# Eight-core transformer pair: linear attention's state sums spread between the value steps, the first MLP's mean squares on TensorE, constant rows of the attention stacks loaded from DRAM

## The diff under test

State sums: that of tile i-1 now stands behind the value step of tile i, and the last of the first segment is a piece of its own. First MLP: the total on GpSimd is gone; behind each block TensorE adds the square's column sums into one PSUM bank with four matmuls of 32 columns of weights by 128 tokens, and VectorE turns the bank once per segment. Every block's square goes to the ring `M.square`, whose slots are freed by those matmuls, and bank 7 leaves the ring of banks. Stacks: the constant rows move behind the 48 rows of parts, the memsets are gone, and four DMAs load 16 rows each (constants or zeros) from a DRAM tensor that has grown from 3 to 32 rows.

```diff
+SHIFT_AT = len(QK_PAIRS) * HD
+QK_REST = QK_AT - SHIFT_AT
...
         for i in range(GRP):
-            yield [("v", s, i)]
-        yield [("state", s, i) for i in range(GRP) if s * GRP + i != NT - 1]
+            yield [("v", s, i)] + [("state", s, i - 1)] * (i > 0)
+        if s * GRP + GRP < NT:
+            yield [("state", s, GRP - 1)]
...
                 if 0 <= m - 2 < BLOCKS:
-                    steps.append(("split", m - 2))
+                    steps += [("split", m - 2), ("mean", m - 2)] + [("mean_turn", (m - 2) // MB)] * ((m - 2) % MB == MB - 1)
...
-        mlp_ring = Ring((4, 7))
+        mlp_ring = Ring((4,))
...
-                elif kind == "inverse":
-                    g, = a
-                    pe.wait_ge("mh_total", mlp_total(g * MB + MB - 1))
-                    out = mlp_take(pe, "inverse", g)
-                    for n in range(GRP):
-                        m = e.matmul(out[:, n:n + 1], M.total[:, g, n * P:(n + 1) * P], const[:, C_MEAN_MLP:C_MEAN_MLP + 1],
-                                     start=True, stop=True, skip_group_check=True)
-                    m.then_inc(signals["mi_sum"], 1)
+                elif kind == "mean":
+                    b, = a
+                    g, hb = divmod(b, MB)
+                    pe.wait_ge("mh_sq_act", b + 1)
+                    if hb == 0:
+                        pe.wait_ge("mi_turn", g)
+                    for j in range(P // HP):
+                        tokens = M.square[:, b % HRING, :].rearrange("p (n j t) -> p n j t", j=P // HP, t=HP)[:, :, j, :]
+                        m = e.matmul(bank[MEAN_BANK][j * HP:(j + 1) * HP, 0:P], const[:, C_MEAN:C_MEAN + HP], tokens, start=hb == 0, stop=hb == MB - 1, skip_group_check=True)
+                    m.then_inc(signals["mh_mean"], 1)
...
-                    if hb == 0:
-                        out = M.total[:, g, :]
-                    else:
-                        act.wait_ge("mh_total", mlp_total(b - HRING) if b >= HRING else 0)
-                        out = M.square[:, b % HRING, :]
-                    e.activation(out, h, ACT.Square).then_inc(signals["mh_sq_act"], 1)
+                    act.wait_ge("mh_mean", b - HRING + 1)
+                    e.activation(M.square[:, b % HRING, :], h, ACT.Square).then_inc(signals["mh_sq_act"], 1)
                 elif kind == "inverse":
                     g, = a
-                    act.wait_ge("mi_sum", g + 1)
-                    sums = bank[mlp_ring.bank("inverse", g)][:, 0:GRP]
-
-                    e.activation(M.root[:, g, :], sums, ACT.Sqrt if g == SEGS - 1 else ACT.Identity, bias=rms_eps[:, :], scale=1.0).then_inc(signals["mi_root"], 1)
+                    act.wait_ge("mi_turn", g + 1)
+
+                    e.activation(M.root[:, g, :], M.msq[:, g, :].rearrange("p (n t) -> p n t", t=HP)[:, :, 0],
+                                 ACT.Sqrt if g == SEGS - 1 else ACT.Identity, bias=rms_eps[:, :], scale=D / MLP).then_inc(signals["mi_root"], 1)
...
+                elif kind == "mean_turn":
+                    g, = a
+                    dve.wait_ge("mh_mean", MB * (g + 1))
+                    e.transpose(M.msq[:, g, :], bank[MEAN_BANK][:, 0:P]).then_inc(signals["mi_turn"], 1)
...
         def mlp_pool(pool):
             e = pool.e
-            for stack in (A.q_stack[:, :, :, :], A.k_stack[:, :, :, :]):
-                e.memset(stack.bitcast(F32), 0.0).then_inc(signals["stack_zero"], 1)
...
-                elif kind == "split":
-                    b, = a
-                    g, hb = divmod(b, MB)
-                    if hb:
-                        pool.wait_ge(*mlp_squared(b))
-                        if hb == 1:
-                            pool.wait_ge(*mlp_squared(b - 1))
-                        else:
-                            pool.wait_ge("mh_total", mlp_total(b - 1))
-                        e.tensor_tensor(M.total[:, g, :], M.total[:, g, :], M.square[:, b % HRING, :], ALU.add).then_inc(signals["mh_total"], 1)
...
-                    at = odd * QK_AT + MROWS + r * HD
+                    at = odd * QK_AT + r * HD
...
-                    pe.wait_ge("mi_root", 1)
+                    pe.wait_ge("sc_bound", 1)
...
-            sp.wait_ge("stack_zero", 2)
             for odd in range(2):
-                e.dma_start(A.k_stack[odd * QK_AT:odd * QK_AT + MROWS].rearrange("c u h t -> c (u h t)"), rows_d).then_inc(signals["rows_in"], 16)
+                rest = slice(odd * QK_AT + SHIFT_AT, (odd + 1) * QK_AT)
+                e.dma_start(A.k_stack[rest].rearrange("c u h t -> c (u h t)"), rows_d[0:QK_REST]).then_inc(signals["rows_in"], 16)
+                e.dma_start(A.q_stack[rest].rearrange("c u h t -> c (u h t)"), rows_d[QK_REST:, 0:NU * 2 * OWN]).then_inc(signals["rows_in"], 16)
...
-        "rows": np.full((MROWS, NU * 2 * S), SHIFT_ONE, np.float16),
+        "rows": np.tile((np.arange(2 * QK_REST)[:, None] < MROWS) * np.float16(SHIFT_ONE), (1, NU * 2 * S)),
```

More of the change, by code:

```diff
@@ L40 @@
 QK_PARTS = 2
-QK_ROWS = MROWS + len(QK_PAIRS) * HD
 QK_AT = 64
+SHIFT_AT = len(QK_PAIRS) * HD
+QK_REST = QK_AT - SHIFT_AT
 QK_BOUND = 2.0 ** 15
@@ L107 @@
     "mx_turn": "two tiles turned", "mx_hi": "their first part", "mx_lo": "their second part", "mh_sum": "products of a hidden block", "mh_gate": "Silu of its gate", "mh_dve": "hidden block",
-    "mh_hi": "its first part", "mh_lo": "its second part", "mh_sq_act": "its square, on ACT", "mh_total": "squares added", "mi_sum": "mean squares", "mi_root": "roots", "mi_inv": "inverse roots",
+    "mh_hi": "its first part", "mh_lo": "its second part", "mh_sq_act": "its square, on ACT", "mh_mean": "mean squares of the blocks so far", "mi_turn": "mean squares turned to tokens", "mi_sum": "mean squares of the last MLP", "mi_root": "roots", "mi_inv": "inverse roots",
     "my_sum": "output projection of a tile", "my_added": "x plus it",
@@ L117 @@
     "rq_cos": "times cosines", "rq_sin": "halves exchanged, times sines", "rq_rot": "rotated", "rq_turn": "rotated tile turned", "rq_hi": "its first part", "rq_lo": "its second part",
-    "ra_part": "parts in DRAM", "stack_zero": "memsets of the stacks", "at_stack0": "stacks of the first keys loaded", "at_stack1": "of the queries", "at_stack2": "of the last keys",
+    "ra_part": "parts in DRAM", "at_stack0": "stacks of the first keys loaded", "at_stack1": "of the queries", "at_stack2": "of the last keys",
     "own_part": "first half of the sequence times its pick", "own_other": "second half times its pick", "own_set": "the core's own tiles",
@@ L401, in program @@
                 M.square = sb("square_h", [P, 4, T], F32)
-                M.total = sb("total", [P, SEGS, T], F32)
+                M.msq = sb("msq0", [P, SEGS, P], F32)
                 M.root = sb("root", [P, SEGS, GRP], F32)
@@ L1053, in program @@
         mlp_order = Order(mlp_steps())
-        mlp_ring = Ring((4, 7))
+        mlp_ring = Ring((4,))
         for step in mlp_order.steps:
-            if step[0] in ("turn", "inverse") or step == ("scale", 3):
+            if step[0] == "turn" or step == ("scale", 3):
                 mlp_ring.take(*step)
@@ L1062, in mlp_take @@
             if had:
-                pe.wait_ge(*(("mi_root", had[1] + 1) if had[0] == "inverse" else ("sc_bound", 1) if had[0] == "scale" else
-                             ("mx_lo", mlp_order.nth(*had) + 1)))
+                pe.wait_ge("mx_lo", mlp_order.nth(*had) + 1)
             return mlp_turn_bank(*key)
@@ L1081, in mlp_squared @@
             return "mh_sq_act", m + 1
-        def mlp_total(m):
-            return m - m // MB
+        MEAN_BANK = 7
         def mlp_pe(pe):
@@ L1496, in mlp_over @@
             engine.wait_ge("mi_root", SEGS)
-            engine.wait_ge("mh_total", (MB - 1) * SEGS)
+            engine.wait_ge("mh_mean", BLOCKS)
             engine.wait_ge("w_scaled", 2)
@@ L1789, in load_shifts @@
                 src = shift_d[u].rearrange("c (h g i) p -> g c h (i p)", g=2, i=NO)[g]
-                e.dma_start(A.q_stack[g * QK_AT:g * QK_AT + MROWS, u, :, :], src).then_inc(signals["gen_shift"], 16)
+                e.dma_start(A.q_stack[g * QK_AT + SHIFT_AT:g * QK_AT + SHIFT_AT + MROWS, u, :, :], src).then_inc(signals["gen_shift"], 16)
         def stacks_in(engine):
@@ L1866, in attend_pe @@
             flag = e.value_load(no_shift[0:1, 0:1], min_val=0, max_val=1)
-            pe.wait_ge("rows_in", 32)
+            pe.wait_ge("rows_in", 64)
             pe.wait_ge(f"at_stack{KEYS_FIRST}", STACK_IN)
```

## What the kernel has to compute

```python
# layer 0, linear attention (the kernel uses chunks of 128 tokens)
q, k = silu(q), silu(k)
kv_new = block_decay * kv + einsum('bhsd,bhse->bhde', ki * k_decay, vi)
out    = (qi * q_decay) @ kv + ((qi @ ki.T) * diag_decay) @ vi
o = o * rsqrt(mean(o * o) + EPS);  o = (u * o) @ W_out.T
x = layernorm(x + o)
# layer 0, MLP: hidden size 1024, ternary weights
gate, up = split(x @ wq_gu.T)
h  = silu(gate) * up
hn = h * rsqrt(mean(h * h, axis=-1) + eps)
x  = layernorm(x + hn @ wq_p.T)
# layer 1: softmax attention with rotary positions, 16 heads of 16
attn = softmax(rope(q) @ rope(k).T / sqrt(16))
x = layernorm(x + (attn @ v) @ Wo.T + bo)
# layer 1, MLP: relu(.)**2, the same RMS norm
```

## The kernel as it stood

| | us |
|---|---|
| median of 3 runs | 310.97 (310.56 to 311.76) |
| profiled execution, its own time | 308.51 |
| its span on the slowest core | 306.7 |
| PE busy | 242.8 (79%) |
| DVE busy | 202.9 (66%) |
| ACT busy | 165.7 (54%) |
| POOL busy | 83.6 (27%) |
| spans of the eight cores | 301.9 to 306.7 |
| mean granted TensorE clock of the cores | 0.919 to 0.931 |

### Its profile

The page is one execution under the profiler, slowest core; times in us unless marked ns, Lnnn a source line. Parts: engine busy times, 40 slices in busy tenths (PEclk is TensorE's granted clock), DMA queues, the critical chain, the costliest instruction groups (busy, mean ns, idle before and its releaser), DMA issues.

```text
span 306.7 us, 4406 instructions; the slowest of 8 cores (301.9 to 306.7 us)
## 1 busy us (share of the span) xinstructions
PE 242.8 (79%) x1624; PEld 125.3 (41%) x1624; DVE 202.9 (66%) x393; ACT 165.7 (54%) x272; POOL 83.6 (27%) x79
## 2 busy tenths in 40 slices
PE   0697999864986879499969989269889999668980
PEld 0244544552543634147648668111111221343540
DVE  2312788998998798989995887505465653355656
ACT  4736344631520159565453464177989999506860
POOL 4030521014000064536453366500532415000000
PEclk9999999997796999979989999758999999976996
DMA  6952452000000062000000337752013000000001
GB/s 155 216 191 68 95 148 68 3 0 2 0 2 0 2 125 94 0 2 0 3 0 1 82 125 158 139 127 27 19 49 72 0 2 1 0 0 2 1 2 68
DMA packets 10228, 15.73 MB, mean 51 GB/s; under 512 B 1110, under 2 KB 7254, under 8 KB 10198
## 3 DMA queue, kind: packets, MB, share of 16 engines
q1 hardware_dynamic: 10204, 15.42, 20.5%
HBM read 13.32 MB, written 2.10 MB: 50 GB/s over the span
## 4 chain that ended last, share of the span: by engine, by line
PE 42%; DVE 24%; issue 12%; ACT 12%; DMA 6%; SPq 2%; POOL 1%; DVEq 0%; ACTq 0%; POOLq 0%
PE psum L681 8%; ACT prob L1917 7%; PE psum L1116 4%; DVE scored L869 3%; PE psum L1896 3%; PE psum L1376 3%; DMA w_qkvu<-in_w_qkvu 3%; PE psum L712 2%; PE psum L1578 2%; PE psum L1391 2%; PE psum L1588 2%; PE psum L1860 2%; PE psum L1143 2%; PE psum L731 2%; DMA k_stack<-key_parts 2%
## 5 line engine op out<-in xcount | busy, mean ns | idle before, releaser
L1917 ACT ACTIVATE prob<-psum 128x1024 f32<-128x1024 f32 x64 | 59.1, 1204 | 8.3 <-PE psum L1886 8.3
L1896 PE MATMUL psum<-prob,v_all 128*32 128x512 f32 x256 | 36.1, 629 | 1.4 <-DVE tq_scale L542 1.4
L1116 PE MATMUL psum<-xT,w_first 128*128 128x512 f16 x128 | 31.0, 395 | 2.3 <-ACT xT L1158 1.0
L681 PE MATMUL psum<-xT,w_qkvu 128*128 128x512 f32 x48 | 23.8, 650 | 10.4 <-DMA w_qkvu<-in_w_qkvu 10.4
L1886 PE MATMUL psum<-q_stack,k_stack 64*128 64x512 f16 x128 | 24.0, 413 | 8.4 <-DMA q_stack<-query_parts 5.6
L1332 POOL TENSOR_TENSOR total<-total,square_h 128x512 f32<-128x512 f32 x14 | 20.3, 1450 | 19.6 <-ACT square_h L1179 19.2
L1886 PEld LDWEIGHTS psum<-q_stack,k_stack 64*128 64x128 f16 x128 | 5.7, 95 | 41.9 <-ACT prob L1917 33.6
L542 DVE TENSOR_SCALAR tq_scale<-psum 128x512 bf16<-128x512 f32 x8 | 5.5, 691 | 26.1 <-PE psum L528 26.1
L869 DVE TENSOR_TENSOR scored<-psum,decay 128x1024 f32<-128x1024 f32 x16 | 19.5, 1218 | 4.1 <-PE psum L712 3.7
L584 POOL TENSOR_TENSOR tq_diff<-tq_mag,tq_raw 128x1024 f32<-128x1024 bf16 x4 | 8.6, 2150 | 43.4 <-DVE tq_mag L568 43.4
L522 ACT ACTIVATE tq_scale<-psum 128x512 bf16<-128x512 f32 x12 | 7.2, 597 | 23.8 <-PE psum L528 23.8
(11 more groups left out here) (205 smaller groups left out, 493.1 us busy)
## 6 DMA issues: line engine op xcount, KB each, us to landing
tq_raw<-in_w_gu SPq DMA_DIRECT2D x4, 512.0 KB, 14.7
tq_raw<-in_w_proj SPq DMA_DIRECT2D x4, 512.0 KB, 4.4
k_stack<-key_parts SPq DMA_DIRECT2D x12, 128.0 KB, 3.8
xT<-in_xT SPq DMA_DIRECT2D x2, 512.0 KB, 9.7
w_qkvu<-in_w_qkvu SPq DMA_DIRECT2D x2, 512.0 KB, 9.1
x<-in_x SPq DMA_DIRECT2D x1, 1024.0 KB, 11.4
tq_raw<-in_w_fc SPq DMA_DIRECT2D x2, 512.0 KB, 6.8
key_parts<-parts SPq DMA_DIRECT2D x4, 256.0 KB, 4.5
```

The costliest lines, as they stand in the source:

```text
L681: m = e.matmul(out, L.w_qkvu[:, k, col:col + P], L.xT[:, s % 2, k, :], start=k == 0, stop=k == KB - 1, skip_group_check=True)
L1116: m = e.matmul(out, M.w_in[:, k, col:col + P], M.xT[:, g, part, k, :], start=first, stop=last, skip_group_check=True)
L1896: m = e.matmul(out_bank(n)[j * HP:(j + 1) * HP, :], v_all[:, kb, u * HU + j, :], A.prob[:, n % 3 * 2 + j // 2, j % 2 * N:(j % 2 + 1) * N], ...
L1917: e.activation(A.prob[:, buf, :], pairs[k % 3][:, :], ACT.Exp, scale=SCORE_SCALE).then_inc(signals["a_exp"], 1)
```

## Timing with the edit

New time over old: 0.986, so faster.

The changed kernel took 306.73 us (306.15 to 307.41, 4 runs) against 311.37 us (310.56 to 312.42) of the kernel before: a ratio of 0.986, interval 0.9825 to 0.9896. On a later occasion, beside the last four experiments, it took 307.66 against 309.30 us: 0.9938 (0.9918 to 0.9957). The kernel before differs more between the occasions than the changed one; by the medians the gain is 1.6 to 4.6 us. Where some executions fell into the chip's second, slower state, a ratio is that of the fast ones alone, while a median counts all of them, which raises it by at most 0.2 us.

A forecast was written before the change was run, and what follows sets the result against it. The prediction took VectorE and TensorE to bound the first MLP by turns, VectorE up to about 140 us. Its terms, +0.7 -2.3 -0.9 -0.5 = -3.0 us, gave 308.0 us, range 305.0 to 311.8.

The forecast's parts named there:

- VectorE was to get about 6 us less: First MLP: 3.5 us from 16 subtractions without GpSimd beside them, up to 2.9 us where the memset lay.
- TensorE was to get 6.8 us of squares and lose 1.9 us of one-column matmuls: First MLP: squares' sums add 6.8 us, the mean's one-column matmuls go (1.9 us); TensorE gets 5 us more net.
- GpSimd's additions were priced at VectorE's drawn-out microseconds: First MLP: without them VectorE wins 3.5 us in 16 subtractions; the seam's normalisation shrinks from 3.65 to 1.38 us.
- The last hidden block was to come 0.7 us later: First MLP: TensorE's idle time before 140 us takes most of the new matmuls; the last hidden block comes +0.7 us.
- The seam: MLP to rotary part: -2.3 us by a shorter normalisation, -0.9 us by the second mean leaving TensorE's queue.
- The state order: Linear stage: four state sums, 2.46 us in a row with short waits for VectorE, covered when apart: -0.5 us.
- The larger load of constant rows: Load of the stacks' constant rows: it has a quiet stretch to land in, 0 us.

The follow-up runs named there:

- the last four experiments: State order alone on the kernel before (309.83 us), the changed kernel again (307.66), the kernel before with two-column additions (301.10), the changed kernel without the turning wait (305.66).

## Looking back

### Why the forecast of 3 us held, and which of its steps did not

The kernel became 4.6 us faster on one occasion (0.986, interval 0.9825 to 0.9896) and 1.6 us on another (0.9938); the forecast was -3.0 us, to 308.0 us in a range of 305.0 to 311.8.

The main cause is that TensorE loses less time in the first MLP. In the kernel before, it waited for a VectorE that GpSimd's additions of squares held up, and behind the waits it ran for a while at its lower clock. With these 14 additions shrunk to two columns and nothing else changed, the kernel before took 301.1 instead of 309.3 us, and the stretch from the last mean square of the linear stage to the last projection of the MLP fell from 67.2 to 59.3 us. The change removes the additions and also fills TensorE with 4.9 us of matmuls net, and in that stretch TensorE's idle time fell from 9.7 to 4.6 us. Which of the two does more is not settled. With additions of the same size put back beside the changed kernel, TensorE idled 5.9 us, so most of the idle time goes even with the additions there. The stretch was then 67.3 us, as long as before the change, but the time was still 0.9914 (0.9881 to 0.9946) of the kernel before. So by the trace their absence makes the gain and by the time hardly any of it. Either way 8.2 us is their price in the kernel before, not what their removal brings in the changed one.

What the change gives back can be put in numbers by difference, which no run takes apart. The kernel with the small additions has 59.3 us in that stretch, the changed kernel without the wait described below 63.4: 4.1 us for the squares on TensorE, net of the one-column matmuls and the memsets, which are gone. The wait that came with the change accounts for 2.2 to 2.8 us more (63.4 to 65.6 and 66.2), and for 2.0 us of the kernel's time (307.66 against 305.66). The constant rows alone gave nothing clear (0.9978, 0.9944 to 1.0012) and the state order alone nothing (1.0006, 0.9977 to 1.0035). The squares on TensorE alone measured 0.9915 (0.9878 to 0.9951).

Point by point:

- VectorE was to get about 6 us less: held. The 16 subtractions went from 14.4 to 10.9 us, 3.5 us as computed, and the four-tile normalisation over the memset from 4.26 to 1.38 us. In the kernel before it is one of the four tiles that took 3.30 of the 4.26 us: it started behind the second memset and ended 0.15 us behind it. From the timeline of the kernel before:

```profile
110.29 3.51 POOL L1313 MEMSET k_stack<- 128x4096 f32 x1
110.65 3.30 DVE L466 TENSOR_SCALAR x<-x,mv,rstd 128x256 f32<-128x256 f32 x1
```

  The Trainium skill, "SBUF — State Buffer", section on who interferes with whom, states that a VectorE instruction with two SBUF inputs contends with a GpSimd instruction that reads SBUF, that one in a two-port mode, which `tensor_scalar` can enter, contends with GpSimd altogether, and that whoever comes second is blocked fully. This trace agrees, with 0.68 us alone and 1.49 us under an addition for the former, and the 3.30 us over a memset for the latter.
- TensorE was to get 6.8 us of squares and lose 1.9 us of one-column matmuls: held to the tenth (6.8 us). Four matmuls of 32 columns of weights take 0.43 us together per block although the mean of one record is 284 ns: they overlap, and in the trace four of these records start within 20 ns. The Trainium skill, "TensorE: Matmul & The Clock Gate", Part 3 on packing small matmuls, says that matmuls on separate tiles of the array run concurrently; this trace agrees.
- GpSimd's additions were priced at VectorE's drawn-out microseconds, 3.5 us in the blocks and 2.3 us at the seam: this step failed. With the additions shrunk in the kernel before, the runs show 7.9 us, 4.5 up to the last hidden block (39.6 to 35.1) and 3.6 behind it (15.9 to 12.3). Late VectorE work had left TensorE idle for 4.20 us in one place, where it waits 1.69 us without the additions, and behind the long gap the granted clock of the window was 0.89 instead of 1.00, so that four blocks' matmuls took 8.77 instead of 7.08 us.
- The last hidden block was to come 0.7 us later: mis-sized, and for an unnamed reason. From the last mean square to the last hidden block the traces show 51.4 us before (6.7 + 5.1 + 39.6) and 52.5 to 53.2 after, +1.1 to +1.8 us. Without the wait that came along it is 50.3 us, 1.1 us earlier than before. The ring of PSUM banks shrank from two banks to one, and the code that takes a step's wait from its predecessor in the ring then made the second turning step (the transposes of the MLP's input) wait 1.72 us for VectorE's reading of a bank it does not use. It stood in the diff as one number and was overlooked.
- The seam, where TensorE goes over from the MLP to the rotary part, was to give 2.3 us by a shorter normalisation and 0.9 us by the one-column matmuls of the second segment: size nearly right, cause half wrong. From the last hidden block to the last projection the time went from 15.9 to 13.1 us, 2.8 less. But with additions put back beside the changed kernel the last normalisation took 3.20 us again and this stretch still 13.3 us. What changed is TensorE: with squares in hand its work ahead of the seam ends 3.3 us behind the start of the last hidden block instead of 1.5 us, and it does not idle. The timeline of TensorE in the kernel before, and behind it that of the changed kernel:

```profile
157.27 0.44 PE L1565 MATMUL psum<-const,x 128*128 128x128 f32 x2 [1.43 <-DVE x L466]
158.93 0.69 PE L1565 MATMUL psum<-const,x 128*128 128x128 f32 x2 [1.22 <-DVE x L466]
159.41 1.91 PE L1578 MATMUL psum<-w_qkv,xT 128*128 128x256 f32 x4
161.11 1.46 PE L1588 MATMUL psum<-w_qkv,xT 128*128 128x256 f32 x4
```

```profile
160.71 0.66 PE L1555 MATMUL psum<-const,x 128*128 128x128 f32 x4
161.62 1.13 PE L1568 MATMUL psum<-w_qkv,xT 128*128 128x256 f32 x4 [0.25 <-ACT xT L1608]
162.59 1.03 PE L1578 MATMUL psum<-w_qkv,xT 128*128 128x256 f32 x4
```

  The same projections take 1.91 and 1.46 us behind the two gaps and 1.13 and 1.03 us without them; the granted clock from 156 to 172 us was 0.89 and is 1.00. From the first rotary transpose to the last projection the time fell by 3.2 us: 1.2 us of clock, 1.2 us of the second gap, and 0.95 us of the one-column matmuls, which are gone, less a new wait of 0.25 us.
- The state order was to give 0.5 us by covered waits: not so. In the first segment four sums apart each pay a wait of their own (0.21 to 0.75 us), and it takes 1.1 us more. The rest of the linear stage is 2.0 us shorter with the order alone changed, so the stage gains 0.9 us; the next stretch gives back 0.6, and the time shows nothing. Why the rest became shorter stays open.
- The larger load of constant rows was to cost nothing: held as far as the runs tell.

So the forecast came out near the middle of the two measurements partly by luck. The last hidden block of the kernel as intended would have come 1.1 us earlier where +0.7 was forecast, 1.8 us on one side; the overlooked wait moved it by 2.2 to 2.9 us to the other. What stays open is why the ratio of the same two kernels was 0.986 once and 0.9938 once, and why the stretches of the traces account for only 1.0 to 1.6 us. The profiled execution of the kernel before took 308.51 us, 2.5 us under its median, so part of the gain was not to be seen in that trace. The kernel before is the one that varied: its mean granted clock was 0.912 where it took 312.69 us and 0.925, on another chip, where it took 309.30.

### What to carry to other kernels

Price an engine that works beside VectorE by what its overlap does to the engine that waits for VectorE, not by the microseconds VectorE itself loses; replacing the helper by almost nothing, in one run, gives the price. Then put the helper back beside the changed kernel too: here the same additions cost 8.2 us of time where TensorE waited for VectorE and 1.1 to 1.7 us of the stretch, nothing clear in the time, where TensorE had work of its own. When a ring of buffers shrinks or a buffer leaves it, list the waits that are derived from it, above all for steps that use a buffer outside it: here one such wait cost about 2 us beside a gain of 1.6 to 4.6. And where a helper's work is moved to the busiest engine, the gain of having the work nowhere (here 8.2 us) is the yardstick, not the time before.

### What the hardware showed beyond expectation

TensorE's clock reacted to short gaps. Two gaps of 1.43 and 1.22 us with 0.44 us of work between them were followed by matmuls at about half speed (1.91 us for four that take 1.13 us). Gaps of 1.72 and 0.78 us with 0.66 us of work between them, at the start of the changed MLP, are the same in every core; in 13 of the 16 cores of its two traces the window had a clock of 0.89, in three it stayed at 1.00. A single gap of 1.69 us in a busy stretch lowered it in none of eight cores. A wait of 1.72 us thus cost up to 2.8 us. With the squares on TensorE and the memsets and additions gone, the granted clock in the window from 124 to 140 us rose from 0.89 to 1.00 in all cores, and with additions put back it stayed at 1.00.
